# Attention scores and exponentials issued one tile further ahead

## What was changed

In PLAN, the scores of tile i+2 (and the mask pieces that go with them, in the first group) are put in front of the transposes of tile i; before, they came behind those transposes and the first piece of filling work. On ScalarE, the exponential of tile i+2, not that of tile i+1, follows the copy of tile i's last chunk, and the exponentials of tiles 0 and 1 are both issued ahead of the first copy. Buffers and waits stay as they were. VectorE takes its order from PLAN, so the masking of tile i+2 now stands in front of the remainder of tile i.

```diff
@@ attention_plan
     for i in range(TILES + 1):
         fill = fill_at.pop(i, [])
+        if i + 2 < TILES:
+            plan += scores(i + 2)
         if i < TILES:
             plan += [("t", n) for n in chunks[i]]
         plan += fill[:1]
-        if i + 2 < TILES:
-            plan += scores(i + 2)
         if i:
             plan += [("av", n) for n in chunks[i - 1]]
         plan += fill[1:]
@@ ScalarE
             for w in PLAN:
                 if w == ("t", 0):
                     exp(0)
+                    exp(1)
...
                     copy(PTh[:, n % NBUF, 0:nb * P], ps[:, bank, 0:nb * P]).then_inc(s_hi, 1)
-                    if n == LAST_CHUNK[i] and i + 1 < TILES:
-                        exp(i + 1)
+                    if n == LAST_CHUNK[i] and i + 2 < TILES:
+                        exp(i + 2)
```

## What the kernel has to compute

```python
scores = (einsum('bhqd,bhkd->bhqk', q_nope, k_nope) + einsum('bhqd,bhkd->bhqk', q_pe, k_pe)) * QKD ** (-0.5)
mask = topk_mask & causal
scores = where(mask[:, None], scores, -inf)
attn = softmax(scores, axis=-1)
out = einsum('bhqk,bhkd->bqhd', attn, v).reshape(b, s, H * VD)
s = out @ o_w
g = silu(ffn(xn))
x = x + s * g
```

## Where the time went without the edit

| | |
|---|---|
| time, median of 3 runs | 216.44 us (216.31 to 216.79) |
| profiled execution, its own time | 215.69 us |
| its span, slowest core (0) | 213.9 us |
| spans of the 8 cores | 205.3 to 213.9 us |
| TensorE busy over the span | 186.1 us (87%) |
| VectorE busy | 156.0 us (73%) |
| ScalarE busy | 130.4 us (61%) |

### Its profile

One profiled execution on the slowest core, in us unless ns is written; L12 is line 12 of the kernel. 1 busy time (PEld: TensorE's weight loads), 2 busy tenths in 40 slices (PEclk: granted clock), 3 DMA queues, 4 the chain that ended last, 5 costly groups with the idle time before them and its releaser, 6 DMA issues.

```text
span 213.9 us, 4100 instructions; the slowest of 8 cores (205.3 to 213.9 us)
## 1 busy us (share of the span) xinstructions
PE 186.1 (87%) x1461; PEld 143.4 (67%) x1461; DVE 156.0 (73%) x365; ACT 130.4 (61%) x286; POOL 49.3 (23%) x54
## 2 busy tenths in 40 slices
PE   0579399999999999998978979988998999989864
PEld 0349396598889999762326857966785777767553
DVE  2285812567999999999997646667899778768653
ACT  2123505237886477699878697898565766666410
POOL 8000000000000251798972445471000000000000
PEclk9999859999999999999999999999999999999979
DMA  6998960999994067590480000000000000000001
GB/s 170 280 306 194 336 216 0 319 345 316 325 332 180 3 208 305 188 331 2 94 349 2 0 3 2 3 0 0 3 2 3 0 3 2 0 3 0 5 0 49
DMA packets 7476, 26.11 MB, mean 122 GB/s; under 512 B 1184, under 2 KB 1824, under 8 KB 6304
## 3 DMA queue, kind: packets, MB, share of 16 engines
q1 hardware_dynamic: 7456, 25.84, 36.9%
HBM read 25.58 MB, written 0.26 MB: 121 GB/s over the span
## 4 chain that ended last, share of the span: by engine, by line
PE 55%; ACT 14%; DMA 10%; issue 8%; DVE 7%; SPq 5%; ACTq 0%
PE ps L931 48%; DMA ireg<-in_iqw 7%; PE ps L1172 6%; ACT treg L628 4%; DMA spare<-in_vow 3%; SPq L315 3%; DVE treg L897 2%; ACT treg L470 2%; ACT Qh L470 2%; ACT pairw L470 2%; DVE Sm L872 2%; SPq L302 1%; ACT treg L584 1%; DVE wearly L905 1%; DVE On L881 1%
## 5 line engine op out<-in xcount | busy, mean ns | idle before, releaser
L470 ACT ACTIVATE treg<-ps 128x384 f16<-128x384 f32 (+4 forms) x56 | 26.1, 504 | 19.8 <-PE ps L1172 19.5
L872 DVE CUSTOM_DVE_ANT_0 Sm<-ps,xreg 128x128 f32<-128x128 f32 (+7 forms) x32 | 24.1, 755 | 11.5 <-ACT xreg L470 7.5
L897 DVE TENSOR_TENSOR treg<-ps,treg 128x384 f16<-128x384 f32 (+3 forms) x48 | 25.1, 551 | 8.5 <-ACT treg L470 8.4
L628 ACT ACTIVATE treg<-Sm,nmax 128x128 f32<-128x128 f32 (+7 forms) x32 | 24.8, 775 | 3.6 <-DVE nmax L872 3.5
L1172 PE MATMUL ps<-ident,treg 128*128 128x128 f32 x144 | 22.0, 280 | 3.5 <-ACT treg L628 3.1
L931 PE MATMUL ps<-xoT,ireg 128*128 128x128 f32 x128 | 19.5, 326 | 4.3 <-DMA ireg<-in_iqw 4.3
L931 PEld LDWEIGHTS ps<-xoT,ireg 128*128 128x128 f32 x128 | 19.1, 241 | 6.0 <-DMA ireg<-in_iqw 5.5
L931 PE MATMUL ps<-KTh,Qh 128*128 128x512 f32 (+3 forms) x48 | 20.2, 422 | 0.3 <-issue 0.3
L931 PE MATMUL ps<-ireg,pairw 128*128 128x512 f32 (+1 forms) x40 | 18.0, 569 | 2.8 <-ACT pairw L470 1.8
L844 DVE MAX8 top<-acc 128x8 f32<-128x1024 f32 x16 | 19.6, 1226 | 0.5
L846 DVE MATCH_REPLACE8 acc<-top,acc 128x1024 f32<-128x1024 f32 x16 | 19.3, 1208 | 0.0
(11 more groups left out here) (172 smaller groups left out, 369.1 us busy)
## 6 DMA issues: line engine op xcount, KB each, us to landing
ireg<-in_iqw SPq DMA_DIRECT2D x4, 1024.0 KB, 15.4
hreg<-in_headw SPq DMA_DIRECT2D x4, 1024.0 KB, 6.8
spare<-in_vow SPq DMA_DIRECT2D x6, 576.0 KB, 10.1
ireg<-in_vow SPq DMA_DIRECT2D x5, 576.0 KB, 10.6
xreg<-in_x SPq DMA_DIRECT2D x4, 512.0 KB, 12.1
pairw<-in_pairw SPq DMA_DIRECT2D x4, 512.0 KB, 7.2
hreg<-in_vow SPq DMA_DIRECT2D x3, 576.0 KB, 4.9
xreg<-in_vow SPq DMA_DIRECT2D x2, 576.0 KB, 6.5
```

Source lines behind the costliest of these rows:

```text
L470: return nc.scalar.activation(out, in_, ACT.Copy)
L628: nc.scalar.activation(Pr[i % 2][:, 0:n], Sm2[i % 2][:, 0:n], ACT.Exp, bias=nmax[:, i:i + 1], scale=-1.0, accum_out=den[:, i:i + 1]).then_ ...
L872: V.tensor_tensor_reduce(Sm2[i % 2][:, 0:n], src, mrep[:, mask_at(b):mask_at(b) + n], -SCALE, 3.0e38, ALU.add, ALU.min, nmax[:, i:i + 1]). ...
L897: V.tensor_tensor(PTl[:, n % NBUF, 0:nb * P], ps[:, bank, 0:nb * P], PTh[:, n % NBUF, 0:nb * P], ALU.subtract).then_inc(s_lo, 1)
```

## On the chip

Change in run time: +2.3%.

The changed kernel takes 221.32 us (220.59 to 222.31), beside 216.46 us for the kernel before (215.41 to 217.09): the ratio is 1.023, with a 95% interval of 1.0194 to 1.0267. It is slower by about 4.9 us. The forecast was 215.0 us. In some executions the cores of one die show a lower granted clock from end to end and the time is longer; such executions stand in no ratio and no interval here.

What follows compares the result with a forecast made beforehand. TensorE was taken to bound the attention stretch. From 216.4 us, less 1.9 us and 1.5 us of waits, plus 2.0 us of longer waits for the copies, came 215.0 us, 8 times in 10 between 212.8 and 217.3 us.

Steps and rivals of the forecast that it cites:

- TensorE bounds the attention stretch: Attention stretch: TensorE is busy 9.46 of 10 us at full clock, while VectorE and ScalarE have 2.4 us or more spare.
- only its waits can be won back: Attention stretch: the change can only win back TensorE's waits; ScalarE's 18.3 us of waiting for transposes cost nothing by themselves.
- the wait of the transposes for their exponential: TensorE at start, groups and drain: nine waits of a tile's transposes, 1.9 us in all, should go.
- a further 1.5 us of waits beside it: Sequencer waits beside the transposes' wait for their exponential should go too, an estimated 1.5 us more.
- the forecast 3.4 us: TensorE's waits: the two forecast savings together, 1.9 us for the transposes' exponential and 1.5 us beside it.
- the wait for the copies grows by about 0.7 us for each group: Output-weight product behind each of the first three groups: longer wait for ScalarE's four copies, 2 us for three.
- its own two terms: Wait for the copies: copies land 0.5 us later behind the longer exponential; TensorE arrives an estimated 0.5 us sooner.
- The counter-case that the forecast named: Waits only traded, copies' wait up over 1 us per group, first tile later: about 217.5 us; chance of over 0.2% slower 0.28.
- a later start of tile 0: First tile, within the counter-case: starts later because its exponential stands behind one more mask copy; no separate size given.

## Review

### Why the prediction was wrong

The forecast was 215.0 us, faster by 1.4 us; the kernel became slower, at 221.32 us (ratio 1.023, 1.0194 to 1.0267). The main cause, shown by two edits that take it away: behind each of the first three head groups TensorE waits for ScalarE's four copies of the group's output, 1.9 us each time and 5.7 us in all where it was 1.8 us (an exponential of 896 columns now stands ahead of the copies, and TensorE comes to them sooner), and behind 10 of the 24 such waits on the eight cores its granted clock (the share of full speed that the chip grants it) falls to 0.50, which costs 1.6 us each. With only the first output-weight product moved one tile later, the changed kernel took 214.18 us (0.9909, 0.9866 to 0.9952, of the kernel before); with only the copies put ahead of the exponential, 215.58 us (0.9899, 0.9746 to 1.0052).

- That TensorE bounds the attention stretch, and that only its waits can be won back, fits the runs: where its waits for the copies went, the time fell, and where only its clock was held up, part of the loss came back. It is a reading of them and was not tested by itself.
- That the wait of the transposes for their exponential, 1.9 us, goes, was right. It is gone from 126 us on. That a further 1.5 us of waits beside it would go was an estimate, and it failed. On core 6, where the clock did not fall behind the copies, the waits that the profile lists for TensorE, other than those for the copies, went from 4.5 to 3.0 us between the first value product and the last group's transposes: the 1.9 us went, and 0.4 us came new. The waits for VectorE's work (the remainder that the f16 copy of a transpose leaves, and the normalized outputs) stayed, 2.6 us before and 2.7 us after. By the length of the stretch the change gave back still less: from the mask operation before the first tile to the last group's transposes core 6 takes 2.7 us more and its waits for the copies are 3.8 us more, so all the rest gave back about 1.1 us, not the forecast 3.4 us. Which of the moved pieces keeps VectorE's waits up was not tested. TensorE's weight loads do wait longer for the remainder, 9.2 us in place of 4.1 us on core 0, but this is no loss by itself: it is 9.7 us in the run of 214.18 us.
- That the wait for the copies grows by about 0.7 us for each group, 2 us for three, had the right mechanism, but this term was mis-sized. It grew by 1.1, 1.6 and 1.1 us, about 3.9 us in all. The exponential in front is 0.53 us longer, as forecast, and TensorE arrives about 0.6 us sooner in the first and third groups, near the forecast 0.5 us, and 1.05 us sooner in the second, which had waited only 0.28 us before. The forecast took 0.7 us as an average over the groups for a sum that its own two terms made 1.0 us.
- The clock was left out. The trace of before showed 1.00 in the stretch read, and the forecast priced a longer wait at its length alone. With seven idle products filling most of each wait, and the copies as late as in the change, the kernel took 218.11 us (1.0109, 1.0064 to 1.0155) and the clock stayed at its full level behind the copies: the falls cost about 2.6 us of the 4.9 us (an estimated 1.3 to 3.9 us by the intervals). As an estimate, 3.8 us of longer waits, less the 1.1 us given back, and 2.6 us of clock add up to 5.3 us, near the 4.9 us measured.
- The counter-case that the forecast named was a wait for the copies that grows by over 1 us in every group and a later start of tile 0, with 217.5 us. Its first half is what happened. The later start, 1.6 us, is there too but cost nothing: by the first value product both kernels have done the same work in the same time, 6.95 and 7.00 us. With the clock held at its full level the kernel measured 218.11 us, near that counter-case; the rest of the way to 221.32 us is the clock that it also left out.
- The idea of the change, to run exponentials a tile ahead, is not refuted: with the product out of the way of the copies the new order takes 214.18 us and the old order with the same move 216.04 us, though their intervals overlap.

Not tried: running the exponentials ahead with the scores left where they were. In the first group, that order would let the exponential of tile 2 wait for a mask copy that stands behind it on the same engine.

### What to carry to other kernels

When work is moved ahead on a busy engine, list every transfer to another engine that this work used to cover, and price each again: here the scores covered not only the exponential but, in part, the copies as well (with the scores alone moved, TensorE's wait for the copies went from 1.8 to 3.2 us). On a queue in order, see also what the moved work now stands in front of; the exponential was not needed for two tiles and still delayed copies that were needed at once. Of TensorE's 1.9 us waits here, 10 of 24 cost another 1.6 us by the clock that followed, so such waits are best moved under other work.

### What the runs showed of the hardware

- Waits of 1.84 to 1.91 us on TensorE, between stretches in which it was busy for over nine tenths of the time (7.78 of 8.20 us on core 0 ahead of the second group's wait), were followed by a granted clock of 0.50 in 10 of 24 cases on the same program, differently on each core. Waits of 0.27 to 1.06 us at the same place (the kernel before, the kernel with the copies put first, and the kernel with the scores alone moved) were followed by none in 72 cases.
- The length of one wait does not settle it. Behind the last group TensorE waits three times in short order (0.48, 0.67 and 0.98 us on core 0 before, with 0.6 us of work between each two); on 4 of 8 cores before and 5 of 8 after, the last 16 products behind these waits ran at the lower clock and took 5.3 to 5.4 us in place of 3.72 us.
- A fall cost 1.6 us: 6.35 against 4.79 us for the same stretch of work on two cores.
- Seven fp32 products of 128x128 with results that nobody reads took 1.73 us and kept the clock at its full level in all 48 waits of two profiles.
